# The second half of FFN2 as seven products per 2x2 block, with block sums on GpSimd and VectorE

### Which function is being tuned?

```python
# per core: 2048 tokens of one sequence, width 2048, hidden width 8192
q, k, v = x @ Wq.T + bq, x @ Wk.T + bk, x @ Wv.T + bv     # 16 heads, 4 key/value heads of 128
sq, sk = elu(q) + 1, elu(k) + 1
attn = (sq @ (sk.T @ v)) / (sq @ sk.sum(tokens) + 1e-6)   # keys and values of the whole sequence
x1 = layernorm(x + attn @ Wo.T)
t(w) = sign(w) * (abs(w) >= 0.7 * mean(abs(w)))           # ternary weights
h = gelu(x1 @ t(w1).T + b1)                               # FFN1
out = layernorm(x1 + h @ t(w2).T + b2)                    # FFN2
```

### What does the change do?

In the second half of FFN2 each of eight quads `v` computes a 2x2 arrangement of output blocks, two row blocks of 128 tokens (one from each 512 tokens) by two blocks of 512 columns, from the two halves of the hidden width. Seven products `G5, G2, G1, G4, G3, G7, G6` of 32 matmuls each replace eight. Five of them take sums or differences of w2 blocks as one operand, and five take sums or differences of activation blocks.

- GpSimd reads the stored ternary blocks back from DRAM in 32 pieces, 16 for each pair of column groups, makes five sums per piece and stores them to `w2s`; SyncE's queue loads whole blocks of 2 MB from `w2s` and `w2qd`, for quads 0 to 3 and again for quads 4 to 7.
- VectorE makes the five activation sums of the next quad (`h_sums`), adds each product into the one or two output blocks that it belongs to (12 additions a quad), and now does the first half's layer norms within quads 4 to 7.
- The activations of the second half are stored in blocks of 128 tokens (`hdc`).
- Small moves: the first block of Wk comes through SyncE's queue as f32 and VectorE casts it; the transposes after the output projection stand one item later; the second threshold's matmul stands one product later and its end behind the next ternary step; at the start of FFN2 some activation loads stand behind w2 loads; the stores of w2 and of the results go through ScalarE's queue in place of GpSimd's.

The core of the diff:

```diff
-    hd = nc.dram_tensor("hd", [2, 2, 128, 64 * 512], BF16, kind="Internal").ap()
+    hd = nc.dram_tensor("hd", [2, 128, 64 * 512], BF16, kind="Internal").ap()
+    hdc = nc.dram_tensor("hdc", [2, 4, 128, 64 * 128], BF16, kind="Internal").ap()
+    w2s = nc.dram_tensor("w2s", [2, 5, 128, 32 * 512], FP8, kind="Internal").ap()
     zs = nc.dram_tensor("zs", [16, 128, 2048], F32, kind="Internal").ap()
-    w2qd = nc.dram_tensor("w2qd", [4, 128, 64 * 512], FP8, kind="Internal").ap()
+    w2qd = nc.dram_tensor("w2qd", [4, 128, 64 * 256], BF16, kind="Internal").ap()
...
+    def w_blk(i):
+        if i == 1:
+            return r18[:, 0:16 * KB]
+        base, o = {2: (rw8, 0), 3: (r38, 0), 4: (rw8, 16), 5: (r38, 32), 6: (r38, 16), 7: (r38, 48)}[i]
+        return base[:, o * KB:(o + 16) * KB]
+
+    def h_slot(k):
+        if k < 6:
+            return r1[:, 8192 + k * 4096: 8192 + (k + 1) * 4096]
+        return mbb[:, 4096:8192] if k == 6 else mcb[:, 0:4096]
+
+
+    H_SLOT = [(2, 5, 7, 3, 0, 1, 4, 6)]
+    for v in range(1, NV):
+        p = H_SLOT[-1]
+        H_SLOT.append((p[1], p[4], p[5], p[2], p[7], p[0], p[3], p[6]))
+
+    def h_op(v, i):
+        return h_slot(H_SLOT[v][i - 1])
...
+    def n_f(v, i):
+        return n_m(NU - 1, M3) + 7 * v + i
+
+    def n_v(v, k):
+        return n_q(NU - 1, VC22) + 12 * v + k
...
+    def n_s(v, k):
+        return 8 + 5 * v + k
...
+        e.dma_start(out=stage(0), in_=wkh[0]).then_inc(d_wk0, 16)
...
-            load_hid(0, 1, 16 * i, 16 * i + 16, d_hb[i])
+        load_hid(1, 0, 16, d_hb[0])
+        load_w2(15)
+        for i in range(1, 4):
             load_w2(15 + i)
+            load_hid(1, 16 * i, 16 * i + 16, d_hb[i])
...
+        def load_h(v, k):
+            half, kk = (0, 0, 1, 1)[k], (0, 1, 1, 0)[k]
+            dst = h_op(v, {A11: G3, A12: G7, A22: G4, A21: G6}[k])
+            e.dma_start(out=dst, in_=hdc[half, v % 4, :, kk * 4096:(kk + 1) * 4096]).then_inc(d_ha[k], 16)
+
+        def load_w(gp, i):
+
+            if i == G5:
+                src = w2qd[2 * gp + 1, :, 8192:16384]
+            elif i == G2:
+                src = w2qd[2 * gp, :, 0:8192]
+            else:
+                src = w2s[gp, {G1: 0, G4: 1, G3: 2, G6: 3, G7: 4}[i]]
+            dst = {G5: r1, G2: rw}[i][:, 0:8192] if i in (G5, G2) else w_blk(i)
+            e.dma_start(out=dst, in_=src).then_inc(d_wl[i - 1], 16)
+
...
-        def reload_w2(g, qt):
-            if qt < 3:
-                e.wait_ge(t_w2, 15 * (3 + g) + 4 * (qt + 1))
-            else:
-                e.wait_ge(t_z, 8 * (4 + g))
-            e.dma_start(out=r38[:, qt * 8192:(qt + 1) * 8192],
-                        in_=w2qd[g, :, qt * 8192:(qt + 1) * 8192]).then_inc(d_w2l[qt], 16)
-
-        e.wait_ge(d_w2s[0], 16 * 32)
...
-            e.wait_ge(d_o2[j], 16 * (3 if j < 2 else 2))
+        for k in (A11, A12, A22, A21):
+            load_h(0, k)
+        for r in range(2):
+            e.wait_ge(d_w2s[r], 16 * 24)
+        e.wait_ge(d_w2t, 64 * 4)
+        load_w(0, G5)
+        e.wait_ge(t_w2, 45 + 4)
+        load_w(0, G2)
+        for r in range(4):
+            e.wait_ge(d_sw[r], n_sw(NSUM, r))
+        e.wait_ge(t_w2, 45 + 8)
+        load_w(0, G1)
+        load_w(0, G4)
+        e.wait_ge(t_w2, 45 + 12)
+        load_w(0, G3)
+        e.wait_ge(t_z, 32)
+        load_w(0, G7)
+        load_w(0, G6)
+        for v in range(1, NV):
+            if v == 1:
+                for r in range(2):
+                    e.wait_ge(d_sw[r], n_sw(SUM_MC, r))
+            else:
+                e.wait_ge(t_m, n_f(v - 2, G6))
+            e.wait_ge(v_bs, n_s(v - 1, S5))
+            load_h(v, A11)
+            e.wait_ge(t_m, n_f(v - 1, G5))
+            load_h(v, A12)
+            if v == 4:
+                load_w(1, G5)
+                e.wait_ge(t_m, n_f(3, G2))
+                load_w(1, G2)
+            e.wait_ge(t_m, n_f(v - 1, G1))
+            load_h(v, A22)
+            e.wait_ge(t_m, n_f(v - 1, G4))
+            e.wait_ge(v_bs, n_s(v - 1, D21))
+            load_h(v, A21)
+            if v == 4:
+                for r in range(4):
+                    e.wait_ge(d_sw[r], n_sw(2 * NSUM, r))
+                load_w(1, G1)
+                load_w(1, G4)
+                for i in (G3, G7, G6):
...
-            e.dma_start(out=x_quarter(0, q), in_=xb[0, q]).then_inc(d_x0[q], 16)
+            if q >= 1:
+                e.dma_start(out=rw[:, q * 2048:(q + 1) * 2048], in_=wkh[q]).then_inc(d_kx[q], 16)
+            e.dma_start(out=x_quarter(0, q), in_=xb[0, q]).then_inc(d_kx[q], 16)
         for q in range(4):
             e.dma_start(out=rw[:, 8192 + q * 2048: 8192 + (q + 1) * 2048],
...
+        def load_piece(n):
+            gp, p = n // NSUM, n % NSUM
+            if p == 0:
+                for r in range(2):
+                    e.wait_ge(d_w2s[r], 192 * (gp + 1))
+            elif p == 8:
+                e.wait_ge(d_w2t, 128 * (gp + 1))
+            for l in range(2):
+                src = w2qd[2 * gp + l].rearrange("p (k c) -> p k c", k=2)[:, :, p * 512:(p + 1) * 512]
+                o = (n % 2) * 2 * KB + l * KB
+                e.dma_start(out=mbb[:, o:o + KB].rearrange("p (k c) -> p k c", k=2),
+                            in_=src).then_inc(d_sr[n % 2], 16)
+
+        e.wait_ge(t_z, 8)
+        load_piece(0)
+        load_piece(1)
+        for n in range(2 * NSUM):
+            gp, p = n // NSUM, n % NSUM
+            b11, b12, b21, b22 = sum_in(n, 0, 0), sum_in(n, 1, 0), sum_in(n, 0, 1), sum_in(n, 1, 1)
+            e.wait_ge(d_sr[n % 2], 32 * (n // 2 + 1))
+            if n == SUM_MC:
+                e.wait_ge(v_bz, 32)
+                e.wait_ge(d_zs[0], 16 * 16)
+                e.wait_ge(d_zs[1], 16 * 16)
+            for k, (x, y, op) in enumerate(((b11, b22, ALU.add), (b21, b11, ALU.subtract),
+                                            (b12, b22, ALU.subtract), (b11, b12, ALU.add),
+                                            (b21, b22, ALU.add))):
+                if k in (0, 2) and n >= 1:
+                    e.wait_ge(d_sw[k // 2], n_sw(n, k // 2))
+                elif k == 4 and n >= 2:
+                    e.wait_ge(d_sw[2 + n % 2], n_sw(n, 2 + n % 2))
+                e.tensor_tensor(sum_out(n, k), x, y, op, saturate=False).then_inc(p_q)
+                if k in (1, 3):
+                    e.wait_ge(p_q, n_qs(31, Q2) + 5 * n + k + 1)
+                    e.dma_start(out=w2s[gp, k - 1:k + 1, :, p * 1024:(p + 1) * 1024].rearrange("k p c -> p k c"),
+                                in_=sum_pair(n, k - 1)).then_inc(d_sw[k // 2], 16)
+                elif k == 4:
+                    e.wait_ge(p_q, n_qs(31, Q2) + 5 * n + k + 1)
+                    e.dma_start(out=w2s[gp, 4, :, p * 1024:(p + 1) * 1024],
+                                in_=sum_out(n, 4)).then_inc(d_sw[2 + n % 2], 16)
...
-            if i - 4 in ENDS:
-                transposes(ENDS[i - 4])
+            if i - 5 in ENDS:
+                transposes(ENDS[i - 5])
...
-            if u == THR2_QUAD:
-                e.wait_ge(v_q, n_q(u - 1, VH1))
-                threshold(1, THR2_BANK)
...
             product(u, M4, w_half_block(2 * j + 1, 1), xblk(P, 1, 0))
+            if u == THR2_QUAD:
+                e.wait_ge(v_q, n_q(u - 1, VH1))
+                threshold(1, THR2_BANK)
...
-        for s in range(2):
-            for g in range(4 if s == 0 else 3):
-                for P in range(2):
...
+        for v in range(NV):
+            for i in range(1, 8):
+                m = 7 * v + i - 1
+                if m < 8:
+                    e.wait_ge(v_z, 25 + m)
+                else:
+                    e.wait_ge(v_q, n_v((m - 8) // 7, F_LAST[(m - 8) % 7 + 1]))
+                if v % 4 == 0:
+                    e.wait_ge(d_wl[i - 1], 16 * (v // 4 + 1))
+                if i not in (G4, G3):
+                    e.wait_ge(v_bs, n_s(v, {G5: S5, G2: S2, G1: S1, G7: D12, G6: D21}[i]))
+                for f in range(32):
+                    ins = e.matmul(PB[f_bank(v, i)], h_op(v, i)[:, f * 128:(f + 1) * 128],
+                                   w_blk(i)[:, f * 512:(f + 1) * 512], start=(f == 0), stop=(f == 31))
+                ins.then_inc(t_m)
...
+        e.wait_ge(d_wk0, 16)
+        e.tensor_copy(rw[:, 0:2048], stage(0)).then_inc(v_wk)
...
+            if j + 1 < 32:
+                tern_w1(2 * (j + 1) + P)
             if u == THR2_QUAD:
                 finish_threshold(1)
-            if j + 1 < 32:
-                tern_w1(2 * (j + 1) + P)
 
...
+        def h_sums(v, which):
+
+            a11, a12, a22, a21 = [h_op(v, i) for i in (G3, G7, G4, G6)]
+            for k in which:
+                e.wait_ge(v_bs, n_s(v, k) - 1)
+                if k == S5:
+                    e.wait_ge(d_ha[A11], 16 * (v + 2))
+                    e.wait_ge(d_ha[A12], 16 * (v + 2))
+                    if v >= 1:
+                        e.wait_ge(t_m, n_f(v - 1, G2))
```

(254 more changed lines are left out.)

257 lines of the change are left out of this document (69 added, 188 removed).

### Where does the old version spend its time?

The page is one execution under the profiler, slowest core; times in us unless marked ns, Lnnn a source line. Parts: engine busy times, 40 slices in busy tenths (PEclk is TensorE's granted clock), DMA queues, the critical chain, the costliest instruction groups (busy, mean ns, idle before and its releaser), DMA issues.

```text
span 2435.3 us, 31979 instructions; the slowest of 8 cores (2423.8 to 2435.3 us)
## 1 busy us (share of the span) xinstructions
PE 2385.1 (98%) x11300; PEld 1090.7 (45%) x11300; DVE 1247.9 (51%) x1399; ACT 726.0 (30%) x1109; POOL 558.8 (23%) x419
## 2 busy tenths in 40 slices
PE   6999999999999999999999999999999999999997
PEld 2444444444444444444444444444444444444443
DVE  1322444455568777777788886556747311200121
ACT  0134677643323666666533333000000000000000
POOL 3000000014335534343434344112212101100000
PEclk9999999999999999999999999999999999999999
DMA  9996887787765888778544445988858577621263
GB/s 159 202 219 210 202 204 188 158 247 242 261 225 190 272 265 259 263 256 263 199 147 164 143 169 185 320 282 281 254 182 282 171 257 251 211 84 55 89 205 114
DMA packets 106956, 507.02 MB, mean 208 GB/s; under 512 B 12976, under 2 KB 12976, under 8 KB 69808
## 3 DMA queue, kind: packets, MB, share of 16 engines
q1 hardware_dynamic: 50400, 323.55, 41.0%
q0 software_dynamic: 27600, 124.80, 19.6%
q10 hardware_dynamic: 28800, 56.64, 7.2%
HBM read 444.11 MB, written 98.57 MB: 223 GB/s over the span
## 4 chain that ended last, share of the span: by engine, by line
PE 90%; DMA 5%; DVE 2%; POOL 1%; issue 1%; DVEq 0%; ACT 0%; POOLq 0%; ACTq 0%; SPq 0%
PE PB L905 30%; PE PB L816 30%; PE PB L743 9%; PE PB L919 5%; PE PB L780 4%; PE PB L717 3%; PE PB L710 3%; PE PB L679 2%; PE PB L807 2%; DMA MC<-w2h 2%; DMA x1s<-R 2%; DMA R<-xres 1%; POOL R L572 1%; DMA R<-xb 1%; PE PB L730 1%
## 5 line engine op out<-in xcount | busy, mean ns | idle before, releaser
L905 PE MATMUL PB<-R 128*128 128x512 fp8e4 x2576 | 559.7, 380 | 8.0 <-DVE R L1037 8.0
L816 PE MATMUL PB<-R,RW 128*128 128x512 bf16 x2400 | 537.6, 379 | 0.0
L905 PEld LDWEIGHTS PB<-R 128*128 128x128 bf16 x2576 | 252.5, 98 | 313.9 <-issue 11.7
L816 PEld LDWEIGHTS PB<-R,RW 128*128 128x128 fp8e4 x2400 | 234.8, 98 | 282.9
L598 POOL TENSOR_TENSOR RW<-MC 128x1024 fp8e4<-128x1024 fp8e4 x120 | 245.0, 2074 | 281.1 <-DVE MC L1037 281.1
L1172 DVE TENSOR_TENSOR MC<-PB,MC 128x512 f32<-128x512 f32 x56 | 38.3, 684 | 412.2 <-PE PB L905 213.9
L743 PE MATMUL PB<-R,MB 128*128 128x512 bf16 x1024 | 231.2, 379 | 0.0
L816 PE MATMUL PB<-R,MC 128*128 128x512 bf16 x960 | 226.8, 379 | 0.0
L905 PE MATMUL PB<-R,RW 128*128 128x512 fp8e4 x784 | 170.4, 379 | 0.0
L1037 DVE SCALAR_TENSOR_TENSOR MC<-MA,thr,MB 128x2048 fp8e4<-128x2048 f32 x64 | 158.3, 2473 | 6.7
L743 PEld LDWEIGHTS PB<-R,MB 128*128 128x128 bf16 x1024 | 100.1, 98 | 120.7
(11 more groups left out here) (143 smaller groups left out, 2570.3 us busy)
## 6 DMA issues: line engine op xcount, KB each, us to landing
MA<-w1h SPq DMA_DIRECT2D x125, 1024.0 KB, 6.3
MB<-w2h SPq DMA_DIRECT2D x108, 512.0 KB, 7.5
MA<-w2h SPq DMA_DIRECT2D x45, 1024.0 KB, 8.0
MC<-w2h SPq DMA_DIRECT2D x19, 1024.0 KB, 8.0
R<-xb POOLq DMA_DIRECT2D x32, 512.0 KB, 70.9
x1s<-R POOLq DMA_DIRECT2D x16, 1024.0 KB, 5.7
hd<-RW ACTq DMA_DIRECT2D x64, 256.0 KB, 4.7
hd<-R ACTq DMA_DIRECT2D x64, 256.0 KB, 5.1
```

The lines of the kernel that those rows point to most:

```text
L816: ins = e.matmul(PB[m_bank(u, i)], w[:, dc * 128:(dc + 1) * 128], x[:, dc * 512:(dc + 1) * 512], start=(dc == 0), stop=(dc == 7))
L905: ins = e.matmul(PB[F2_BANK[P][cc]], hid(fc, P)[:, cc * 128:(cc + 1) * 128], w2q_sb(s, g, q)[:, j * 512:(j + 1) * 512], start=(fc == 0), s ...
```

### How fast was the old version?

| | before |
|---|---|
| time, median of 3 runs | 2436.54 us (fastest 2434.98 us) |
| the profiled execution | 2437.03 us, span 2435.3 us on the slowest core |
| spans of the 8 cores | 2423.8 to 2435.3 us |
| TensorE (matmul) busy | 2385.1 us, 98% of the span, 11300 matmuls |
| VectorE busy | 1247.9 us, 51% |
| ScalarE busy | 726.0 us, 30% |
| GpSimd busy | 558.8 us, 23% |
| DMA | 507.02 MB, mean 208 GB/s |
| granted TensorE clock, slowest core | 0.995 |

### What was predicted before the run?

The prediction took TensorE's run of matmuls to bound the last part of the kernel. It summed 2436.5 - 55 (fewer matmuls) - 4 (small moves) + 8 (late block sums) = 2385 us, range 2368 to 2411 us.

### Did it help?

Change in run time: +5.7%.

| | before | after |
|---|---|---|
| time, median of 10 runs | 2436.82 us | 2576.25 us |
| ratio, 95% interval | | 1.0567 [1.0551, 1.0584] |
| the profiled execution's span | 2435.3 us | 2575.7 us |
| first half of FFN2 ends (first matmul of the second half) | 1980.6 us | 2067.6 us |
| last matmul ends | 2422.8 us | 2562.5 us |

What follows compares the result with a forecast made beforehand.

Steps and rivals of the forecast that it cites:

- TensorE alone sets the time: Last part of the kernel: the chain of waits is one run of matmuls from 1588.28 to 2422.84 us.
- The saving of 55 us: Second half of FFN2: 2048 matmuls become 1792 of the same size, 256 x 215.9 ns less on the path.
- Sixteen pieces fit behind the first half's groups: First half of FFN2: GpSimd has room for sixteen pieces of block sums at some 15.4 us each.
- Some 8 us late: Quad 4, third product: its 2 MB block of sums, wanted at 2188 us, comes late; last pieces end near 2186 us.
- VectorE's work fits into a quad's 48 us: Second half of FFN2: VectorE's work for a quad fits into that quad's 48 us; no time was added for it.
- The 4 us credited to the small moves: Estimated saving on the 21.5 us wait for first blocks and the 8.0 us wait for a ternary block.
- The strongest way to the other side: GpSimd needs 17 us a piece, late blocks queue, 30 to 40 us waiting in quads 4 and 5; 0.42 within 2%.

### Why was the prediction wrong?

The main cause of the measured 5.7% is GpSimd's long additions for the block sums. With each of them cut to one or to three additions on 8 of its 1024 columns, and all loads and stores kept, the kernel took 2459.8 and 2457.7 us in place of 2576.3 us: some 117 of the 139 us were gone. The additions cost time in two places.

In the first half of FFN2 they stand beside VectorE's ternary steps. The pair of instructions for a ternary block went from 3.6 to 6.5 us, TensorE waited 82.4 us for such blocks where it had waited 8.0 us, and the first half ended 87.0 us late. With the sums held back until the first half was over it ended only 5.1 us later than in the kernel before. And 64 such additions alone, put beside the ternary steps of the kernel before, made it 70.5 us slower.

In the second half the sums come late and hold up VectorE again: with the second sixteen pieces left out (a piece is five additions with their loads and stores) that half was 71 us shorter.

- **"TensorE alone sets the time" held for the kernel before and not for the one after.** A ternary pair of 3.6 us could feed a TensorE that takes 3.5 us a block, because VectorE runs a set of banks ahead. At 6.5 us that lead was used up in each of the later groups, and VectorE became the pace.
- **The saving of 55 us was right.** A product of 32 matmuls that waits for nothing starts 6.91 us after the one before it, which is 215.9 ns a matmul as forecast, and 256 are gone. It was given back more than three times over: 87.0 us in the first half, 108.0 us in the second.
- **"Sixteen pieces fit behind the first half's groups" is the step that failed.** It counted GpSimd's time, 15.4 us a piece (its terms as written add to 15.2 us), and found room. Pieces that ran without ternary steps beside them did take 15.4 us, sixteen of them from 1992.7 to 2239.7 us. But the sum held no term for what an addition takes from VectorE. The term measures 62 to 64 us: as the median of the eight cores the first half ended at 2065.0 us with full additions, at 2003.3 us with one small addition in place of each and at 2001.4 us with three. The sums' transfers, at a pace above the change's, make 22 to 24 us more (1979.1 us with no sums in the first half), and 7 us remain open (1972.5 us in the kernel before, reckoned back from the last matmul).
- **"Some 8 us late" for the block sums: the mechanism was right, the size was not.** The wait was 48.7 us, and taking away the second sixteen pieces shortened the second half by 71 us in all, low clock after the wait and the disturbed activation sums included. TensorE stood ready at 2299.7 us, GpSimd finished its last piece at 2334.9 us, and the load behind it took most of the rest; the forecast 8 us went by a load of 17.63 us "at its worst", though the same chain of waits holds one of 21.33 us. Two more of the step's numbers were off. The last twelve pieces began 60 us after the end of the first half, not 19 us: GpSimd waited 75.3 us for the last results, whose stores and loads ran at the same time as loads of 2 MB blocks, 35.23 us for the longest; that these blocks slowed them is a reading of the trace. And the pieces took 17.3 us each (2127.2 to 2334.9 us): beside VectorE's activation sums, which take both inputs from SBUF, two additions took up to 6.73 us in place of 3.97 us, and once GpSimd waited 9.2 us for a store.
- **"VectorE's work fits into a quad's 48 us" was true of its busy time and false of its order.** With the second sixteen pieces left out VectorE still stood 78.3 us in quads 4 to 7 waiting for residual rows and 37.7 us for the first half's rows; the activation sums of the next quad stand behind these waits, and TensorE waited 29.3 us in its second half. That part of the loss is a reading of the trace, not an experiment.
- **The 4 us credited to the small moves can't be seen.** The two waits that they were to touch stayed: 21.6 us for the first blocks where it had been 21.5 us, and 8.6 us for the first ternary block that was waited for where it had been 8.0 us. FFN2 began at 1523.8 us in place of 1528.2 us on the slowest cores, but as the median of the eight cores at 1521.6 us after and 1521.3 us before.
- **The strongest way to the other side, as told, was too narrow**: it gave 2412 us, saw GpSimd's pieces slow down, to 17 us each, and missed that VectorE would slow with them.

The trace of the kernel before could have warned. At the start of FFN1 a ternary step of VectorE met one of the few long GpSimd additions (timeline, start us, length us, engine, line, operation):

```profile
773.64 1.29 DVE L1034 TENSOR_SCALAR MB<-MA,thr 128x2048 fp8e4<-128x2048 f32 x1 [2.17 <-PE PB L807]
...
775.33 9.84 POOL L583 TENSOR_TENSOR R<-R 128x4096 bf16<-128x4096 bf16 x1 [9.30 <-DMA x1s<-R]
779.58 6.67 DVE L1034 TENSOR_SCALAR MB<-MA,thr 128x2048 fp8e4<-128x2048 f32 x1 [2.20 <-DMA MA<-w1h]
```

The same TENSOR_SCALAR takes 1.29 us alone and 6.67 us beside the addition, and ends 1.1 us after the addition (786.25 against 785.17 us). In the rest of FFN1 GpSimd's additions cost little (the two ternary instructions took 1.35 and 2.46 us in the mean, against 1.28 and 2.35 us alone): the additions waited for a ternary step to end, and VectorE then mostly added PSUM banks, which kept their 0.68 to 0.69 us.

### What carries over to other kernels?

Work given to an idle GpSimd was free here only while VectorE ran instructions that it doesn't hold up: before placing such work, list what VectorE does at that time, and charge each instruction of the kinds that were slowed here (two inputs from SBUF, or the TENSOR_SCALAR of one) with the GpSimd instructions beside it (2.35 us became 6.17 us). The engine that feeds TensorE needs this check most: its slack was the lead of one group, and 6.5 us per 3.5 us of matmuls used it up. When an experiment shortens an engine's work, look at what its queue then sends faster; one small addition in place of a long one moved the wait from the engine to the loads. And read the other cores before building on a difference of 20 us: the first half of one run ended over a span of 28 us on its eight cores.

### What did the runs show of the hardware?

- **Neither engine always wins.** Two GpSimd additions back to back held a VectorE instruction for 3.82 us; a small GpSimd addition that started 0.07 us behind a VectorE instruction took 2.34 us where another took 0.21 us, and ended with it. The start times don't tell who will wait: in the first case VectorE's instruction started 0.03 us before the additions. A VectorE instruction that reads PSUM and one SBUF tensor was not touched (684 ns before and after), nor the bn_stats of one SBUF tensor (694 ns before and after).
- **The TENSOR_SCALAR with a single SBUF tensor was slowed as well** in the change, from 1285 ns to a mean of 2956 ns. With the 64 additions in the kernel before it kept 1284 ns; between 1755 and 1763 us of its timeline, for one, nothing but the issue of a DMA stands beside it.
- **A long wait costs TensorE twice.** In the stretch from 2300 to 2350 us, with the wait of 48.7 us, the granted clock was 0.54 of its 2.4 GHz level, near the 1.2 GHz level, and the first product behind the wait took 8.74 us where a product without a wait before it takes 7.07 us. In the first half TensorE's waits grew by 75.6 us, but the half itself by 91.4 us, from 452.4 to 543.8 us on the slowest cores; the matmuls behind the waits took the rest, at a granted clock of 0.86 between 1800 and 1900 us.
